# Six key slots, five tiles per next expert, one projected chunk per batch, and rows scaled later in an attention and expert kernel

## The diff under test

- `h_ring` gets six slots. The first group of a batch uses slots 0 to 3, each later group 4, 5, 2, 3, and the one count of consumed keys is split into three.
- The loop of a batch projects chunk 0 in its first pass alone.
- The four operations that scale a batch's rows in place move from the end of `second_rows` to behind the copies and the split of the next features (`scale_rows`), except in the last three batches.
- Normalised rows `xn` have one buffer and not two, so a batch is normalised one turn later.
- The next expert's tiles are filled in the order 2, 0, 3, 1, 4 (before: 0, 2, 1, 3, 2, 4, with tile 2 filled twice), and the waits of `up` count accordingly; the calls on ScalarE and VectorE follow (`x_high` on ScalarE not shown).

```diff
@@ -37,7 +37,10 @@
     APART = 2
-    assert NG > APART
+    EXTRA = 2
+    PASSES = 32
+    FIRST_CHUNKS = 1
+    assert NG > APART and NG <= PASSES and APART == 2 and G == 2 * EXTRA
     assert DC * COL == P and G <= COL
@@ -141,24 +144,24 @@
         gw_rows = part(prelude, "gw_rows", [E, D])
+        part(prelude, "apart_from_ring", [P, 504])
         gate_sel = part(prelude, "gate_sel", [P, 2, P])
         gate_rows = part(prelude, "gate_rows", [P, 2, HB_ * T])
         blank = part(prelude, "blank", [P, PAY])
         prelude.close()
 
 
-        h_ring = part(attention, "h_ring", [P, G, DC, S])
+        h_ring = part(attention, "h_ring", [P, G + EXTRA, DC, S])
         rho_rows = part(attention, "rho_rows", [P, S])
-        featT1 = part(attention, "featT1", [P, DC, S])
         z = part(attention, "z", [P, NI, T])
         pw = part(attention, "pw", [P, 2, NI, T])
-        part(attention, "apart_from_prelude", [P, 1496])
+        featT1 = part(attention, "featT1", [P, DC, S])
         logit_rows = part(attention, "logit_rows", [P, S])
 
 
         W_high = part(attention, "W_high", [P, DC, D], f32r)
         W_low = part(attention, "W_low", [P, DC, D], f32r)
-        xn = [part(attention, f"xn{k}", [P, NI, D]) for k in (0, 1)]
+        xn = part(attention, "xn", [P, NI, D])
         xnT_high = part(attention, "xnT_high", [P, DC, S], f32r)
...
@@ -292,8 +297,8 @@
 
-        FILLS = [s for p in range(NU // 2 - 1) for s in (p, p + 2)]
-        assert sorted(set(FILLS)) == list(range(NS))
+        FILLS = [s for p in range(NU // 2 - 1) for s in (p + 2, p)][:NS]
+        assert sorted(FILLS) == list(range(NS)) and NS == NU // 2 + 1
         PRE_FILLS = B + 2 + 2 * DC
...
@@ -567,17 +572,26 @@
                 for t in which:
-                    wait_apart(act, s_hfree, (k0 + g) * G + t + 1)
+                    if t < EXTRA:
+                        wait_apart(act, s_hearly, (k0 + g) * EXTRA + t + 1)
+                        later = min(g, 1) if isinstance(g, int) else (g + (PASSES - 1)) // PASSES
+                        slot = t + G * later
+                    else:
+                        wait_apart(act, s_hlate, (k0 + g) * EXTRA + t - EXTRA + 1)
+                        slot = t
+                    slot = slice(slot, slot + 1) if isinstance(slot, int) else ds(slot, 1)
                     for c in range(DC):
                         at = g * G + t
                         col = slice(at, at + 1) if isinstance(at, int) else ds(at, 1)
-                        ins = act.activation(h_ring[:, t, c, :], featT[bb % 2][:, c, :], ACT.Tanh,
+                        ins = act.activation(h_ring[:, slot, c, :].rearrange("p k s -> p (k s)"), featT[bb % 2][:, c, :], ACT.Tanh,
                                              bias=txtT[:, c, bb, col])
                     ins.then_inc(s_h, 1)
 
             def keys(bb, n, k0):
                 if bb > 1:
                     act.wait_ge(s_ffree, DC * (bb + 1))
+                if 0 < bb < B - 1:
+                    act.wait_ge(s_hfirst, bb)
                 with act.Fori(0, n) as g:
@@ -608,15 +622,14 @@
                     act.wait_ge(s_lnx, 4)
-                    normalise(3)
                     act.wait_ge(s_ldl, 5 * 16)
                 if 1 <= bb:
                     score_exp(bb - 1)
                 if 2 <= bb:
                     gate_exp(bb - 2)
-                if bb + 4 < B:
+                if bb + 3 < B:
                     act.wait_ge(s_tfull, (bb + 3) * DC)
-                    normalise(bb + 4)
+                    normalise(bb + 3)
                 if 1 <= bb:
@@ -624,6 +637,7 @@
             act.wait_ge(s_ffree, DC * B)
+            act.wait_ge(s_hfirst, B - 1)
             some_keys(B - 1, k0, 0, range(G // 2))
...
@@ -876,6 +890,7 @@
             moments(pre, [1])
+            dve.wait_ge(s_tfull, DC)
             normalise(1)
...
@@ -984,6 +999,10 @@
                 ep.link(dve.tensor_copy(tokid[:, :], pos[:, 3, :]))
+
+            def scale_rows(bb):
+
+                scale, offset = affine[:, 0, :], affine[:, 1, :]
                 for i in range(NI):
@@ -999,6 +1018,8 @@
                 end = score_rows(*key_groups(bb))
+                if bb == 1:
+                    dve.wait_ge(s_blank, 16)
                 if 1 <= bb:
@@ -1014,6 +1035,8 @@
                 read_raw(bb + 2)
+                if 1 <= bb:
+                    scale_rows(bb - 1)
 
...
@@ -1123,14 +1149,15 @@
                     if not last:
-                        x_rows(fill, e + 1, p, 0)
-                        x_rows(fill, e + 1, p + 2, 1)
+                        x_rows(fill, e + 1, p + 2, 0)
+                        if not tail:
+                            x_rows(fill, e + 1, p, 1)
                     hidden(j, 0)
                     if not last:
-                        x_low(fill, e + 1, p, 0)
+                        x_low(fill, e + 1, p + 2, 0)
                     w2_low(j, 0)
-                    if not last:
-                        x_low(fill + 1, e + 1, p + 2, 1)
+                    if not (last or tail):
+                        x_low(fill + 1, e + 1, p, 1)
                     if not (last and tail):
...
@@ -1296,28 +1323,38 @@
 
-            def key_products(kk):
+            def key_products(kk, first):
                 wait_apart(pe, s_rfree, kk + 1)
                 for t in range(G):
+                    slot = t if first or t >= EXTRA else t + G
                     wait_apart(pe, s_h, kk * G + t + 1)
                     for c in range(DC):
-                        ins = pe.matmul(bankR[c * COL:c * COL + G, :], wsel[:, c, t, :], h_ring[:, t, c, :],
+                        ins = pe.matmul(bankR[c * COL:c * COL + G, :], wsel[:, c, t, :], h_ring[:, slot, c, :],
                                         start=(t == 0), stop=(t == G - 1))
-                    ins.then_inc(s_hfree, 1)
+                    if t >= EXTRA:
+                        ins.then_inc(s_hlate, 1)
+                    elif not first:
+                        ins.then_inc(s_hearly, 1)
+                    elif t == EXTRA - 1:
+                        ins.then_inc(s_hfirst, 1)
 
             def scores(bb, n, k0):
                 if bb > 0:
                     pe.wait_ge(s_zs, bb)
                 with pe.Fori(0, n) as g:
-                    key_products(k0 + g)
-                    if bb + 2 < B:
-                        pe.wait_ge(s_tfree, (bb + 3) * DC)
-                        project_chunk(0)
+                    with pe.If(g < 1):
+                        key_products(k0 + g, True)
+                        if bb + 2 < B:
+                            pe.wait_ge(s_tfree, (bb + 3) * DC)
+                            for c2 in range(FIRST_CHUNKS):
+                                project_chunk(c2)
+                    with pe.Else():
+                        key_products(k0 + g, False)
                     tokens_first(k0 + g, g)
 
             def last_scores(n, k0):
                 with pe.Fori(0, n) as g:
-                    key_products(k0 + (g + APART))
+                    key_products(k0 + (g + APART), False)
                     tokens_first(k0 + (g + APART), g + APART)
@@ -1335,8 +1372,10 @@
                     expert_counts(bb - 2)
-                for c2 in range(1, DC):
+                for c2 in range(FIRST_CHUNKS, DC):
                     ins = project_chunk(c2)
+                    if c2 == FIRST_CHUNKS:
+                        ins.then_inc(s_hearly, EXTRA)
                 ins.then_inc(s_ffull, DC)
@@ -1345,11 +1384,12 @@
             expert_counts(B - 4)
-            key_products(k0)
+            key_products(k0, True)
+            pe.sem_inc(s_hearly, EXTRA)
             pe.wait_ge(s_zs, B - 1)
             tokens_first(k0, 0)
             expert_counts(B - 3)
-            key_products(k0 + 1)
+            key_products(k0 + 1, False)
             tokens_first(k0 + 1, 1)
@@ -1454,7 +1494,8 @@
                     b = base + 2 * p
-                    up(e, j + 1, 1, n, b)
+                    done = base + (7 * p + 2) // 4
+                    up(e, j + 1, 1, n, done)
                     with pe.If(p < 1):
@@ -1462,10 +1503,10 @@
                     n_up = pe.value_load(tiles_ctl[0:1, ds(e_up, 1)], min_val=1, max_val=NS)
-                    up(e_up, j + 2, 0, n_up, b)
+                    up(e_up, j + 2, 0, n_up, done)
 
                     def next_rows(m):
-                        with pe.If(p < NU // 2 - 1):
+                        with pe.If(p < NU // 2 - 1 - m):
                             fill(b + m, m, j + 2)
```

More of the change, by code:

```diff
@@ L231, in xattn_moe_kernel @@
         s_h = sem("tanh_ready")
-        s_hfree = sem("rho_key_done")
+        s_hearly = sem("first_two_keys_of_a_group_done")
+        s_hlate = sem("last_two_keys_of_a_group_done")
+        s_hfirst = sem("first_group_of_a_batch_done")
         s_rfree = sem("bankR_read")
@@ L515, in normalise @@
                 for i in range(NI):
```

(25 more changed lines are left out.)

## The computation

```python
# x (8, 512, 512), ctx (8, 77, 512), mask (8, 77); 8 experts, D = 512, F_FF = 2048
def xattn(features, textual, q_masks):            # features = layernorm(x)
    txt_proj = einsum('btd,de->bte', textual, Ws)
    feat_proj = einsum('bfd,de->bfe', features, W)
    h = tanh(txt_proj[:, None] + feat_proj[:, :, None] + b)      # (b, f, t, d)
    rho = einsum('bftd,d->bft', h, w) + (1 - q_masks) * -1e30
    att = softmax(rho, axis=-1)
    txt_h = einsum('bft,btd->bfd', att, textual)
    return tanh(txt_h @ Wcw.T + bcw) * features + tanh(txt_h @ Wcb.T + bcb)
def ffn(h):                                       # h = layernorm(x), top-1 of 8 experts
    probs = softmax(h @ gate_w.T + gate_b); idx = argmax(probs); top = max(probs)
    # each token takes the next of its expert's 640 slots; those past 640 are dropped
    hdn = relu(buf[e] @ w1[e] + b1[e]); eout = hdn @ w2[e] + b2[e]
    return eout[idx, slot] * top * keep
x = x + xattn(layernorm(x), ctx, mask)
x = x + ffn(layernorm(x))
```

## The kernel as it stood

| what | before |
|---|---|
| time, median of 3 runs | 1182.35 us (1180.58 to 1183.68) |
| profiled execution, its own time and its span | 1181.75 us, 1180.0 us |
| mean granted TensorE clock | 0.961 |
| busy: TensorE, VectorE, ScalarE, GpSimd | 91%, 57%, 49%, 9% |
| tanh into `h_ring` (L574): 400 passes | 246.9 us busy |
| ScalarE's idle time before them, until the key products of TensorE (L1304) | 33.3 us, 6 times |

### Its profile

The page is one execution under the profiler, slowest core; times in us unless marked ns, Lnnn a source line. Parts: engine busy times, 40 slices in busy tenths (PEclk is TensorE's granted clock), DMA queues, the critical chain, the costliest instruction groups (busy, mean ns, idle before and its releaser), DMA issues.

```text
span 1180.0 us, 20074 instructions
## 1 busy us (share of the span) xinstructions
PE 1071.7 (91%) x5897; PEld 849.8 (72%) x5898; DVE 671.3 (57%) x1381; ACT 580.2 (49%) x931; POOL 107.7 (9%) x222
## 2 busy tenths in 40 slices
PE   6998989998866089999999999999999999999995
PEld 4674546564521068888889998889999999988994
DVE  6953616661571455666565447776445544576964
ACT  3487797769788243433433333443333233244441
POOL 1000002220224200010001001001000100010101
PEclk9999999999968579999999999999999999999998
DMA  9740001110122433244234224434222522253430
GB/s 302 296 165 1 37 0 72 72 72 0 73 86 81 167 127 108 73 140 148 80 109 152 71 71 137 154 119 157 71 71 71 172 77 86 92 192 107 135 124 22
DMA packets 79511, 126.50 MB, mean 107 GB/s; under 512 B 7765, under 2 KB 40661, under 8 KB 79473
## 3 DMA queue, kind: packets, MB, share of 16 engines
q1 hardware_dynamic: 69025, 100.01, 25.0%
q0 software_dynamic: 8336, 26.01, 6.0%
q10 hardware_dynamic: 2112, 0.01, 0.1%
HBM read 91.62 MB, written 37.90 MB: 110 GB/s over the span
## 4 chain that ended last, share of the span: by engine, by line
PE 57%; issue 3%; DVE 2%; DMA 2%; ACT 0%; POOL 0%; DVEq 0%; POOLq 0%; ACTq 0%; SPq 0%
PE PS L1395 29%; PE PS L1444 26%; DMA xin<-dispatched 2%; PE PS L1383 1%; DVE hh L1071 1%; DVE y_out L1114 1%; DVE xl L1091 1%; ACT relu_out L669 0%; POOL out_dram L489 0%; DVE y_out L1101 0%; DVE w2l L1062 0%; DMA dispatched<-x_all,slot_idx 0%; PE PS L1410 0%; DVE hx L1085 0%; POOL dispatched L478 0%
## 5 line engine op out<-in xcount | busy, mean ns | idle before, releaser
L669 ACT ACTIVATE relu_out<-PS,b1T 128x512 f32<-128x512 f32 (+1 forms) x256 | 137.4, 580 | 432.9 <-PE PS L1395 365.6
L574 ACT ACTIVATE h_ring<-featT,txtT 128x512 f32<-128x512 f32 x400 | 246.9, 710 | 33.6 <-PE PS L1304 33.3
L1395 PE MATMUL PS<-xh,w1h 128*128 (+2 forms) x704 | 234.9, 334 | 9.3 <-DVE xl L1091 5.4
L1395 PE MATMUL PS<-xh,w1l 128*128 (+2 forms) x704 | 234.3, 333 | 0.0
L1395 PE MATMUL PS<-xl,w1h 128*128 (+2 forms) x704 | 234.1, 332 | 0.0
L1071 DVE CAST hh<-relu_out 128x512 fp32r<-128x512 f32 x192 | 82.2, 428 | 251.8 <-ACT relu_out L669 251.8
L1444 PE MATMUL PS<-w2h,hh 128*128 128x512 f32 x506 | 203.0, 401 | 0.0
L1444 PE MATMUL PS<-w2l,hh 128*128 128x512 f32 x506 | 197.9, 391 | 0.0
L1444 PE MATMUL PS<-w2h,hl 128*128 128x512 f32 x506 | 197.6, 391 | 0.0
L1395 PEld LDWEIGHTS PS<-xh,w1h 128*128 128x128 f32 x704 | 133.6, 190 | 19.9 <-issue 12.5
L1395 PEld LDWEIGHTS PS<-xl,w1h 128*128 128x128 f32 x704 | 133.5, 190 | 6.7
(11 more groups left out here) (193 smaller groups left out, 1109.2 us busy)
## 6 DMA issues: line engine op xcount, KB each, us to landing
w1s<-in_L_ffn_w_dram SPq DMA_DIRECT2D x64, 512.0 KB, 4.3
w2s<-in_L_ffn_w_dram SPq DMA_DIRECT2D x64, 512.0 KB, 3.6
dispatched<-blank POOLq DMA_DIRECT2D x1, 10320.0 KB, 33.6
xin<-dispatched SPq DMA_DIRECT2D x7, 1290.0 KB, 7.7
x_all<-in_x_dram SPq DMA_DIRECT2D x8, 1024.0 KB, 14.0
out_dram<-x_all SPq DMA_DIRECT2D x8, 1024.0 KB, 4.8
b2wide<-in_L_ffn_b_dram SPq DMA_DIRECT2D x8, 256.0 KB, 8.1
xin<-dispatched SPq DMA_DIRECT2D x5, 258.0 KB, 3.4
```

Source lines behind the costliest of these rows:

```text
L574: ins = act.activation(h_ring[:, t, c, :], featT[bb % 2][:, c, :], ACT.Tanh, bias=txtT[:, c, bb, col])
L669: ins = act.activation(relu_out[:, f, cols], src, ACT.Relu, bias=b1T[:, ds(j * QF + f, 1)])
L1395: ins = pe.matmul(dst, wt[k][:, c, f * P:(f + 1) * P], xt[:, ds(e % 2, 1), c, a:z].rearrange("p k n -> p (k n)"), start=(c == 0 and m == 0 ...
```

## Forecast, written ahead of the run

ScalarE's tanh passes were taken to bound attention, TensorE the experts. Boundaries 27 us, less 12 us for the clock, plus 5.5 us from the experts, made about 20 us: 1162 us, range 1146 to 1176 us.

## Timing with the edit

Change in run time: -0.73%.

The changed kernel takes 1174.11 us (median of 5 runs, 1171.55 to 1176.49) where the kernel before takes 1182.58 us (five runs, the three of the table and two more): the ratio is 0.9927, with a 95% interval of 0.9906 to 0.9948. It is about 8.5 us faster, where 20 us were forecast.

The account below looks back on a forecast made before the run.

Parts of the forecast that it names:

- the direction: Whole kernel: predicted to get faster, chance 0.85; the same 0.08, slower 0.07.
- the experts gain 5 to 6 us from seven fills fewer: Expert stage: seven fills go, about 3 us of TensorE, and perhaps half of its 5.4 us wait for split tiles.
- two more slots and the other moves shorten ScalarE's waits by up to 27 us: Attention, changes of batch: ScalarE runs about 5.0 us further ahead, cutting 33.3 us of waits by at most about 27 us.
- the four middle boundaries: Attention: the 4.99 us ScalarE wait of the boundary shown and three like it, claimed to be covered by two more slots.
- dropping the last repeated chunk of a batch frees its time from the boundary: Attention: 13 repeated chunks leave TensorE, the last of a batch from the boundary itself; part of the 27 us bound.
- the clock would fall and eat 12 us, 3 to 6 us a boundary: Attention: passes without a chunk lower TensorE's clock, so a boundary of about 15 us grows, eating about 12 of 27 us.

## Afterwards

### Why the forecast had the direction right and the size wrong

The main cause of the measured outcome: the change holds three gains, and its own removal of repeated chunks takes back nearly as much as the largest of them. Five fills per next expert gave 5.7 us of the expert stage (766.8 to 761.1 us; alone they brought the kernel from 1182.9 to 1175.9 us). Two more slots, with the single buffer of normalised rows, gave about 8.4 us (1175.9 to 1167.4 us, with the chunk projected in every pass as before). Scaling a batch's rows later gave about 1.8 us (1167.4 to 1165.7 us), which is near the noise. Projecting the chunk in the first pass alone cost 8.4 us (1165.7 to 1174.1 us), because TensorE's granted clock fell from 1.00 to 0.91 over 55 to 315 us of the span (1.00 is 2.4 GHz; the other level that it takes, 0.50, is 1.2 GHz).

- **The forecast said that the experts gain 5 to 6 us from seven fills fewer.** Right, 5.7 us, and its split was near. About 3 us were to come from TensorE's own time for the fills and half of 5.4 us from a shorter wait for split tiles. That wait fell by 1.7 us, from six pauses to four (5.4 to 3.6 us, without a pause of 1.87 us that both traces have and only the later one puts down to the split). It leaves 4.0 us for the seven fills, 0.57 us each, where the forecast had at most 0.6 us. Each of the seven experts that fill for another gained 0.4 to 1.4 us; the last one, which fills nothing, gained nothing (62.2 us between the last two results in both traces).

- **The forecast said that two more slots and the other moves shorten ScalarE's waits by up to 27 us, some 5.0 us at each of five boundaries.** This is the step that failed. With the chunk back in every pass and so the clock at 1.00 the waits for key products fell only from 33.3 to 20.4 us, and the slots with the scaling gave 10.2 us of time (1175.9 to 1165.7 us). At the four middle boundaries, where the forecast left nothing of some 5.0 us each, 1.0 to 1.3 us remained and, at three of them, a second wait of 1.3 to 1.4 us. The forecast subtracted the tanh time of two keys from the old wait. But with four slots ScalarE waits for the first key product of the new batch, and with six for the third, which TensorE ends about 1.8 us later (half of the 3.62 us that four keys take). Behind it stands a new wait, of 0.7 to 1.4 us in the batches of three groups or more, the last one apart: the third group wants slots 4 and 5 again, which the second group's key products free only after the first pass's chunk. And the lead isn't kept: at a batch's end ScalarE needs gates that VectorE computes from TensorE's last scores. In the batch of two groups TensorE's last key product ended 3.6 us after ScalarE's last tanh; before the change it was 1.2 us.

- **The forecast said that dropping the last repeated chunk of a batch frees its time from the boundary.** Nearly nothing came of that: at full clock the stretch from a batch's last key product to the next one's first is 16.5 us without that chunk and, with the same work besides, 17.0 us with it. The chunk's 2.8 us had covered VectorE's copy of the scores, for which TensorE now waits 1.1 us, and a pause of about 1.0 us behind the folding of the scores, for which the trace names no wait.

- **The forecast said that the clock would fall and eat 12 us, 3 to 6 us a boundary.** The mechanism is right; the size was too large. In the passes without a chunk TensorE was busy for 2.3 to 3.4 of 5 us, in short pieces, while the clock was still high, and in the 5 us around or behind the ends of four batches the granted clock was 0.50 to 0.83. The stretches there then took 17.9 to 19.1 us, 1.2 to 2.1 us more than with the chunks, at a mean clock of 0.77 to 0.91; the fifth, at 1.00, took 16.5 us. With the chunks in every pass the clock stayed at 1.00 and the kernel took 1165.7 us, against 1174.1 us without. Taken alone into the kernel before, the removal made it slower, from 1182.9 to 1188.2 us. What the forecast did not see is the sign of the whole part: it counted the removal as a gain at the boundary with a cost, and it is a cost with almost no gain.

So two errors partly cancelled, which is luck: the gains at the boundaries were put at 27 us and are about 10 us, the cost of the clock at 12 us and is about 8 us. In all 20 us were forecast and 8.5 us measured.

That the clock is the cause rests on two runs in which chunks were added and taken away, on the durations of the same products (2.05 us for four at the lower level, 1.09 us at the higher), and on stretches of the same work: after the fifth batch it took 16.49 us at a clock of 1.00 in the changed kernel and 19.34 us at 0.82 where the repeated chunks stood between the second and the third key. What stays open: no run set the clock by itself, and no run had the two slots without the single buffer of normalised rows, so their shares of the 8.4 us are not known.

### What to carry to other kernels

Work that looks redundant can hold TensorE's clock, here at 1.00 and not 0.91: before it goes, look at the granted clock in stretches where less of it is done, and ask what runs right behind them. When a ring gets more slots, don't subtract their production time from the old wait: find which consumer step releases the next slot then, when that step runs, and what the producer meets next. Such filling work also has to stand where it covers another wait: the same 13 chunks cost 19 us more than none between two keys (1193.2 against 1174.1 us) and saved 8 us in front of a wait for VectorE (1165.7 us).

### What the runs showed of the hardware that was not expected

The clock fell although TensorE was never idle for long. In the changed kernel's passes without a chunk its pauses were at most 1.5 us each, as in this timeline of the sixth batch, and still the last key product here ran at the lower level (1.82 us for what took 1.04 us before):

```profile
272.58 1.05 PE L1317 MATMUL PS<-fold,rho_rows 128*128 128x4 f32 x8 [1.11 <-DVE rho_rows L924]
274.18 1.90 PE L1332 MATMUL PS<-h_ring,wsel 128*4 128x512 f32 x16 [0.54 <-issue]
276.87 1.04 PE L1332 MATMUL PS<-h_ring,wsel 128*4 128x512 f32 x8 [0.80 <-ACT h_ring L586]
279.32 1.82 PE L1332 MATMUL PS<-h_ring,wsel 128*4 128x512 f32 x8 [1.41 <-ACT h_ring L586]
```

So it did not take a longer pause than these to lower it here. The run with the repeated chunk between the second and the third key adds to this: its clock was 0.66 in two 5 us rows inside its passes (175 to 180 and 315 to 320 us) and 0.66 and 0.58 in the rows behind two batches (225 to 230 and 260 to 265 us), although every later pass held a chunk. With the chunk behind the fourth key it was 1.00 from 55 to 315 us.
